# Moving one matmul of the residual in among the attention scores

### What does this kernel compute?

```python
        E0 = jax.nn.sigmoid(jnp.einsum('bchw,oc->bohw', x, illum_w))
        fused = (1.0 - E0) * f_illum + E0 * f_refl
        return fused + x
...
        q = jnp.einsum('oc,bcn->bon', wq, xf) + bq[:, None]
        k = jnp.einsum('oc,bcn->bon', wk, xf) + bk[:, None]
        v = jnp.einsum('oc,bcn->bon', wv, xf) + bv[:, None]
        attn = jnp.einsum('bcn,bcm->bnm', q, k) / n
        attn = jax.nn.softmax(attn, axis=-1)
        out = jnp.einsum('bcm,bnm->bcn', v, attn).reshape(b, c, h, w)
        return gamma * out + x
```

### What was edited?

The second product into the bank of the residual (`SMALLW[S_MOUTW]` by GM) is issued inside the loop of the scores, ahead of the third score product (second image, first half) of the first attention. Before, it stood ahead of all of them. The first product (G) stays where it was. No operation is added or dropped.

```diff
             pe.matmul(bank(B_F)[:, 0:L], SMALLW[:, S_OUTW, :], G[:, :], start=False, stop=False)
-            pe.matmul(bank(B_F)[:, 0:L], SMALLW[:, S_MOUTW, :], GM[:, :], start=False, stop=True)\
-                .then_inc(f_done, 1)
 
             for a in range(2):
...
                         if (b, ch) == (1, 1):
 
                             pe.wait_ge(*((xo_ready, 1) if a else (x2_ready, 1)))
+                        if (b, ch) == (1, 0) and not a:
+
+                            pe.matmul(bank(B_F)[:, 0:L], SMALLW[:, S_MOUTW, :], GM[:, :], start=False, stop=True)\
+                                .then_inc(f_done, 1)
                         pe.matmul(bank(B_S[b][ch])[:, 0:L], Q[a][of_image(b), ch * P:(ch + 1) * P],
                                   K[a][of_image(b), :], start=True, stop=True).then_inc(s_done, 1)
```

### What does the profiler show before the change?

How to read it: one execution, slowest core, us unless ns; L and a number is a source line. 1 busy time by engine, 2 the same in 40 slices (tenths; PEclk the granted TensorE clock), 3 DMA queues, 4 the chain that set the end, 5 groups by cost and what they waited for, 6 DMA issues and landing times.

```text
span 76.0 us, 1304 instructions; the slowest of 8 cores (75.3 to 76.0 us)
## 1 busy us (share of the span) xinstructions
PE 67.8 (89%) x432; PEld 43.6 (57%) x432; DVE 56.1 (74%) x106; ACT 49.0 (65%) x102; POOL 24.8 (33%) x49
## 2 busy tenths in 40 slices
PE   5999999679999999996999969979999998997940
PEld 2323756454554577773875747748885774754510
DVE  4452888998693087789999999999997278269720
ACT  1569499997332535999899995969941368229500
POOL 7930006883999321171000003334213005002200
DMA  0889999940000000034343000000000000000001
GB/s 6 223 119 251 289 262 231 230 82 9 0 0 4 0 0 0 0 69 114 72 103 70 0 0 0 0 4 0 9 0 0 0 0 0 0 0 0 0 0 35
DMA packets 2902, 4.14 MB, mean 55 GB/s; under 512 B 880, under 2 KB 2448, under 8 KB 2768
## 3 DMA queue, kind: packets, MB, share of 16 engines
q1 hardware_dynamic: 2704, 4.00, 22.7%
q10 hardware_dynamic: 192, 0.06, 0.3%
HBM read 3.21 MB, written 0.07 MB: 43 GB/s over the span
## 4 chain that ended last, share of the span: by engine, by line
PE 60%; DVE 14%; issue 13%; ACT 7%; POOL 2%; POOLq 1%; DVEq 0%
PE PSUM L635 7%; PE PSUM L433 5%; PE PSUM L483 5%; PE PSUM L514 5%; DVE HST L1144 4%; PE PSUM L837 3%; PE PSUM L474 3%; PE PSUM L444 3%; PE PSUM L791 3%; PE PSUM L613 3%; PE PSUM L819 3%; PE PSUM L502 2%; PE PSUM L595 2%; DVE MN L1187 2%; PE PSUM L829 2%
## 5 line engine op out<-in xcount | busy, mean ns | idle before, releaser
L1144 DVE TENSOR_TENSOR_SCAN HST<-DA,DBX 128x512 f32<-128x512 f32 x10 | 12.4, 1236 | 0.5 <-ACT DA L947 0.3
L1093 DVE TENSOR_TENSOR MB<-PSUM,WX 128x1024 f32<-128x1024 f32 x9 | 10.8, 1221 | 1.4 <-ACT WX L871 1.0
L635 PE MATMUL PSUM<-HC,WIDE 128*128 128x256 f32 x40 | 10.2, 382 | 0.0
L613 PE MATMUL PSUM<-BC,SELBC 128*128 128x256 bf16 x40 | 6.8, 273 | 1.4 <-DVE DBX L1130 0.5
L635 PEld LDWEIGHTS PSUM<-HC,WIDE 128*128 128x128 f32 x40 | 6.9, 190 | 1.0 <-DVE HC L1160 0.2
L333 POOL TENSOR_TENSOR HS<-AB,HS 64x256 f16<-64x256 f32 x7 | 4.6, 674 | 7.3 <-DVE HS L1084 7.0
L871 ACT ACTIVATE WX<-PSUM 128x512 f32<-128x512 f32 x9 | 5.3, 597 | 2.6 <-PE PSUM L474 2.6
L1130 DVE TENSOR_TENSOR DBX<-PSUM,U 128x512 f32<-128x512 f32 x10 | 6.7, 667 | 0.0
L433 PE MATMUL PSUM<-WARM 128*128 128x512 bf16 x14 | 5.7, 524 | 0.9 <-POOL WARM L309 0.9
L1155 DVE TENSOR_TENSOR HC<-HST,PSUM 128x512 f32<-128x512 f32 x9 | 6.1, 676 | 0.0
L613 PEld LDWEIGHTS PSUM<-BC,SELBC 128*128 128x128 f16 x40 | 3.4, 97 | 4.5 <-DVE HC L1155 1.2
(11 more groups left out here) (197 smaller groups left out, 148.0 us busy)
## 6 DMA issues: line engine op xcount, KB each, us to landing
WIDE<-in_wide SPq DMA_DIRECT2D x1, 1216.0 KB, 9.7
SMALLW<-in_small SPq DMA_DIRECT2D x1, 416.0 KB, 11.4
DTG<-DT SPq DMA_DIRECT2D x6, 64.0 KB, 2.1
U<-UP SPq DMA_DIRECT2D x6, 64.0 KB, 2.0
SELBC<-in_selbc SPq DMA_DIRECT2D x1, 256.0 KB, 11.1
FIRST<-in_first SPq DMA_DIRECT2D x1, 252.0 KB, 3.3
SELXY<-in_selxy SPq DMA_DIRECT2D x1, 192.0 KB, 4.6
SELPH<-in_selph SPq DMA_DIRECT2D x1, 192.0 KB, 5.6
```

The costliest lines, as they stand in the source:

```text
L613: mm = pe.matmul(bank(to)[:, j * L:(j + 1) * L], SELBC[:, SJ * t + SU * u + j, :], scan_order(BC[:, g, :], g), start=True, stop=True)
L635: mm = pe.matmul(to, WIDE[:, W_SUMC if g < NG else W_SUMH, :], scan_order(HC[:, n % 2, j, :], g), start=(n == 0 and j == 0), stop=last)
L1093: dve.tensor_tensor(MB[:, t % M_RING, :, :], bank(HAT_BANKS[t % 2] + 1, 2).rearrange("p (c n) -> p c n", c=NC2), WX[:, t % 2, :].unsqueeze ...
L1144: dve.tensor_tensor_scan(HST[:, i, :, :].rearrange("p s n -> p (s n)"), DA[:, n % DA_RING, :, :].rearrange("p s n -> p (s n)"), DBX[:, i, ...
```

### What were the times without the change?

| what | value |
|---|---|
| time, median of 3 | 77.89 us (77.81 to 77.94) |
| profiled execution | 77.75 us, span 76.0 us on its slowest core |
| cores' spans | 75.3 to 76.0 us |
| granted TensorE clock | 1.000, core 2 at 0.998 |
| busy: PE / DVE / ACT / POOL | 67.8 / 56.1 / 49.0 / 24.8 us |
| chain that ended last | PE 60%, DVE 14%, issue 13%, ACT 7%, POOL 2% |
| 60 to 62 us: PE / DVE / ACT busy | 2.00 / 1.00 / 0.96 us |

### What happened to the run time?

Run time went up by 2.3%.

The changed kernel took 79.63 us (79.47 to 79.89, 4 executions) against 77.85 us before, a ratio of 1.0228 (95% interval 1.0200 to 1.0256): 1.78 us slower. The forecast was 78.24 us, in a range of 77.95 to 78.60.

A forecast was written before the change was run, and what follows sets the result against it. The prediction took a chain from Q and K through scores, first exponential, reciprocal and scaling to the transposes as the bound, TensorE near full; 0.45 us lost less 0 to 0.15 gained, about +0.35, gave 78.24 us, range 77.95 to 78.60.

The forecast's parts named there:

- mostly hidden while Q and K were made: First attention, ahead of the scores: the residual's second product, two passes of about 0.22 us, cost little in its old place.
- the scores would start 0 to 0.15 us earlier: First attention: without the product ahead, scores start at 60.3 to 60.45 us instead of 60.45, a gain of 0 to 0.15.
- the 0.22 us between Q's end and the scores: First attention: Q ends at 60.23, scores start at 60.45; the second attention's 0.27 us gap suggested Q alone sets the start.
- The late X2 copy: ScalarE's copy to X2 (0.38 us), after the moved product, starts at about 61.55 us instead of 60.56, ending at about 61.93.
- the first exponential by 0.3: First attention, ScalarE: the first exponential, behind the X2 copy, slips about 0.3 us from 61.64, the other three behind it.
- the fourth score by 0.9: First attention: the fourth score waits for the X2 copy, from about 61.2 to about 62.1 us; value products end nearly 0.9 later.
- the product now starts after two scores, at about 60.9: First attention, TensorE: the moved product starts at about 60.9 us and, taking 0.59 us, ends at about 61.5.
- later waits to swallow a part: The wait between the two sets of transposes gives back some of the loss; no separate size given.
- the forecast 0.35: Net loss for the whole kernel: 0.45 us lost less 0 to 0.15 gained, about +0.35 us.

### Why the prediction had the direction right and the size wrong

The 1.78 us are two losses. On every core the part from VectorE's last gating step (GM) to the residual addition that ends the first attention took 9.75 us instead of 8.85, which is 0.90 us. And on one to three cores of each execution TensorE's granted clock fell to one half, which adds the other 0.88 us to the slowest core. About half of the first is the moved product's own time, which nothing hides in its new place, and the other half is what the product does to the four score products around it. The second follows the stretch of scores that is drawn out in this way.

**The main cause.** The four score products use 32 rows of TensorE each, those of their image. Before, the passes of the two images ran side by side: the first passes of both began within 0.02 us of each other, and all eight passes started inside 0.9 us. The moved product uses all 128 rows. Put between image 0's two scores and image 1's two, it lets the second image start only when the first and the product are through. With the product left in its old place and a product of only 32 columns at the new one, the kernel took 78.31 us instead of 77.85, and each core lost 0.44 us of the 0.90 us that the change costs it. With the moved product in the middle, but one score of each image ahead of it and one of each behind it, the first product that reads X2 started 3.75 us after GM, against 4.56 us with the images apart (in both, the fourth score had another bank) and 3.13 us before. So 0.81 of those 1.43 us were the lost overlap. This agrees with the Trainium skill, page "TensorEngine Tiling (Array Packing)", section "Tiling Modes": tiles work independently, and "Mode switching requires drain". The trace shows the drain as a pause of 0.33 us in the weight loads at each change between 32 and 128 rows.

**The other half: the product was free where it stood.** The prediction said that it was mostly hidden while Q and K were made, and that the scores would start 0 to 0.15 us earlier. They started 1.85 us after GM began instead of 1.97, 0.12 us earlier, so this term held. Its reason was not quite right: it put the 0.22 us between Q's end and the scores down to Q alone, but with the product gone the first score pass came 0.10 us after Q's end. The other 0.12 us had been the product ahead. In its new place nothing hides the product: with it there a core took 9.75 us, and with the 32-column product there instead 9.29, so it costs 0.46 us per core.

**The late X2 copy was the wrong mechanism to lead with.** The prediction saw the copy move by about 1.0 us, the first exponential by 0.3 and the fourth score by 0.9, and built the loss on these. They do move, and further than forecast: the copy starts 3.62 us after GM instead of 2.08, the first exponential 3.90 instead of 3.16. But TensorE's own stream had become longer than that chain. With the fourth score in another bank, so that it needs no copy, only 0.11 us per core came back (79.59 us against 79.63). The late first exponential was hidden too. On core 0, at full clock, in the changed kernel:

```profile
62.54 0.46 ACT L1025 ACTIVATE PB<-PSUM,MN 128x256 f32<-128x256 f32 x1
...
62.89 0.42 DVE L1189 TENSOR_REDUCE MN<-PSUM 128x1 f32<-128x256 f32 x1 [0.83 <-PE PSUM L793]
...
63.34 0.16 DVE L1195 RECIPROCAL RC<-SUM 128x1 f32<-128x1 f32 x1
```

The exponential ended at 63.00 us and its sum was ready by 63.09, but its reciprocal stands behind the minimum of the third score in VectorE's program, and that score was late. The softmax chain is a close second limit all the same: with the images' overlap given back, a core still took 9.56 us, 0.71 more than before, and there the chain ran from the late scores through VectorE's minima, the reciprocal and GpSimd's scaling to the transposes. The step that failed is "the product now starts after two scores, at about 60.9": it took the two scores of one image to last 0.45 us where they and the border last 1.03, since in the trace of the kernel before the one row of eight passes hid that two streams shared it. Counted from GM the moved product was forecast at 2.42 us and started at 2.88; the product that reads X2 moved by 1.54 us, not by 0.9.

**What was given back.** The prediction expected later waits to swallow a part. They did: of the 1.54 us by which the product that reads X2 moved, 0.64 us went into TensorE's waits before the two sets of transposes, and the per-core loss was 0.90 us instead of the forecast 0.35.

**The clock was missing altogether.** The prediction had no term for it. After the stretch in which only 32 of 128 rows were in use apart from the product, the granted clock fell to one half, 1.2 GHz, for over 3 us in the profiled execution of the changed kernel. Such a core took 11.43 us from GM to the end of the first attention where the others took 9.75, a loss of 1.68 us, and it set the time: 0.88 of the 1.78 us. By the mean clocks, 6 of 32 cores fell in four executions. That the fall hangs on this stretch is shown by giving the overlap of the images back with the product still in the middle: no core of 40 fell and the kernel took 78.57 us, where the same kernel with the images apart had 8 of 32 and 79.59 us. With the 32-column product alone, where the stretch from the first score to X2's first reader is 2.23 us instead of 2.82, none of 80 fell. Whether its length or its few rows count is less sure: with two full-array products added to the changed kernel (0.33 us per core) 1 of 32 cores fell, and with two as long on 32 rows (0.23 us per core) 6 of 32, as in the changed kernel. TensorE was busy at every moment from 60 us to the fall at 62.9 us on the fallen core; the last idle time before it, 0.24 us ahead of the scores, was there as well in the kernel of which no core of 40 fell. The Trainium skill, page "TensorE: Matmul & The Clock Gate", section "What's actually happening", says that a monitor sets the clock by how busy the array has lately been. These runs bear that out only in part: the fallen core's array was busy all the time, but for most of it with few of its rows.

**What stays open.** Why one core falls and not its neighbour, which does the same work: in the changed kernel's profile the fall came 5.2 us after GM on core 4 and not on seven others, and in the traces of its variants three more cores fell 4.7 to 5.0 us after GM. No run put the X2 copy behind the first exponential: that the late exponentials cost nothing more in the changed kernel is read from the trace alone, where the transposes of the full-clock cores follow the products ahead of them without a wait, while before they waited for the scaled weights. How the 0.44 us that the 32-column product costs a core divides between lost overlap and the changes of array shape was not timed apart.

### What carries over to other kernels?

In these runs small products in different rows of the array ran side by side only while nothing of full size stood between them in the program. A full-array product put between them cost its own time, a pause at each border and the overlap of what it parted. Ahead of the group it cost the least here (77.85 us; behind the group it was not tried). If it must stand in the middle, order the small ones so that each side of it holds one of every row group (78.57 us against 79.59). And judge a move on TensorE by the granted clock of all cores as well: after a busy but thin stretch it was halved on one to three cores of eight, and the slowest core is the time.

### What was unexpected of the hardware?

- The order of starts is not the program's order across row groups. The program issues both scores of image 0 ahead of image 1's, yet in the kernel before two passes start at 60.45 and 60.47 us, while the four passes of one image alone take 1.10 us and start 0.2 us or more apart. Each score has two passes, and the second one carries its semaphore's increment; of the first four passes the two without it start first (60.45, 60.47), then the two with it (60.77, 60.79). So image 1's first score must have run beside image 0's first, ahead of image 0's second.
- With full-array work added the median was lower, 79.2 us instead of 79.63, with 0.33 us more on every core at full clock: one core of 32 fell instead of 6. The intervals overlap, so it may be chance.
- One fall to half clock costs its core 1.68 us. In the changed kernel the falls cost the slowest core's time 0.88 us.
